# Odd batch entries keep the four 32-token blocks of a chunk in reverse order

### Which function is being tuned?

```python
alpha = sigmoid(alpha_logit)                       # (heads, 64)
def step(h, qkv):                                  # over the 1024 tokens
    q, k, v = qkv
    h = alpha[None, :, :, None] * h + k[..., :, None] * v[..., None, :]
    return h, einsum('bhi,bhij->bhj', q, h)
o = o * silu(xn @ Wg.T + bg)
x = layernorm(2 * x + o @ WO.T + bO)
x = layernorm(x + shared(x) + sum of the top 2 of 8 experts(x))
```

### What was edited?

For odd b, the tokens of a chunk lie on the partitions with their four blocks of 32 in reverse order (tokens 96 to 127 first), while the order inside a block stays. x is loaded, and the result stored, in five pieces instead of one: one for the two even entries, and one for each of the four blocks of the odd entries. The score product of block a of an odd entry then takes its keys from partitions 96 - 32a on and writes the columns 0 to 128 - 32a. The decay tables of q and of kbar and the mask get a second, reversed version. At the start this needs a second spread tile, eight more transposes and more copies. Three tiles of the second stage share the memory of the state.

```diff
+        def rows_between(sp, sbuf, dram, to_dram, tells):
+            sbuf = sbuf.rearrange("p (i r) d -> p r i d", r=2)
+            dram = dram.rearrange("p (i r d) -> p r i d", i=NB // 2, r=2)
+            pairs = [(sbuf[:, 0], dram[:, 0])]
+            for a in range(NBL):
+                here, there = slice(BL * a, BL * a + BL), slice(P - BL * a - BL, P - BL * a)
+                pairs.append((sbuf[here, 1], dram[there, 1]))
+            for s, d in pairs:
+                sp.dma_start(*((d, s) if to_dram else (s, d))).then_inc(tells, 16)
...
-            sp.dma_start(flat(x_in), x[0]).then_inc(x_loaded, 16)
+            rows_between(sp, x_in[:], x[0], False, x_loaded)
...
-                        keys = slice(BL * a, BL * a + BL)
+                        first_key = P - BL - BL * a if b % 2 else BL * a
+                        keys = slice(first_key, first_key + BL)
+                        queries = slice(0, P - BL * a) if b % 2 else slice(BL * a, P)
...
-                            last = pe.matmul(ps_a[h][keys, b, BL * a:P], kd[rows, u, b, keys], qd[a][rows, u, b, :],
+                            last = pe.matmul(ps_a[h][keys, b, queries], kd[rows, u, b, keys], qd[a][rows, u, b, :],
...
-                    decay = q_decay[:, p, 0:P - BL * a].unsqueeze(1).to_broadcast([P, NB, P - BL * a])
-                    last = pool.tensor_tensor(qd[a][:, u], q_sb[:, u, :, BL * a:P], decay, ALU.mult)
+                    width = P - BL * a
+                    decay = q_flat[:, 2 * P * p:2 * P * p + 2 * (P + BL * a)].rearrange("p (r w) -> p r w", r=2)[:, :, 0:width]
+                    queries = q_sb[:, u].rearrange("p (i r) t -> p i (r t)", r=2)[:, :, BL * a:2 * P - BL * a]
+                    last = pool.tensor_tensor(qd[a][:, u].rearrange("p (i r) w -> p i r w", r=2),
+                                              queries.rearrange("p i (r w) -> p i r w", r=2),
+                                              decay.unsqueeze(1).to_broadcast([P, NB // 2, 2, width]), ALU.mult)
...
+            then(dve.tensor_copy(q_tables[:, :, P:2 * P].rearrange("p n (a t) -> p n a t", a=NBL),
+                                 q_decay.rearrange("p n (a t) -> p n a t", a=NBL)[:, :, ::-1, :]))
             dve.nop().then_inc(tables_done, 1)
...
+            dve.tensor_copy(spread[0], to_end[:].unsqueeze(3).to_broadcast([P, NP, NBL, BL]))
+            dve.tensor_copy(spread[1], to_end[:, :, ::-1].unsqueeze(3).to_broadcast([P, NP, NBL, BL])).then_inc(spread_done, 1)
...
-                sp.dma_start(out[g], fin[:, u].rearrange("p b d -> p (b d)")).then_inc(stored[u], 16)
+                rows_between(sp, fin[:, u], out[g], True, stored[u])
```

More of the change, by code:

```diff
@@ L81, in attention_and_experts @@
         maskf = sb("maskf", [P, P])
-        mask = sb("mask", [P, P], I32)
+        mask = sb("mask", [P, 2, P], I32)
+        maskr = sb("maskr", [P, P])
         iota8 = sb("iota8", [P, NEXP])
@@ L94, in attention_and_experts @@
         k_decay = sb("k_decay", [P, NP, BL])
-        q_decay = sb("q_decay", [P, NP, P])
-        kbar_decay = sb("kbar_decay", [P, NP, P])
+        q_flat = sb("q_flat", [P, NP * 2 * P + 2 * (P - BL)])
+        q_tables = q_flat[:, 0:NP * 2 * P].rearrange("p (n w) -> p n w", n=NP)
+        q_decay = q_tables[:, :, 0:P]
+        kbar_decay = sb("kbar_decay", [P, NP, 2, P])
         to_end = sb("to_end", [P, NP, NBL])
@@ L105, in attention_and_experts @@
         kbar, v_sb, og = (sb(n, [P, 2, NB, P]) for n in ("kbar", "v_sb", "og"))
-        spread = og[:].rearrange("p u b (a t) -> p (u b) a t", a=NBL)
         att = sb("att", [P, 2, NB, P])
+        spread = [t[:].rearrange("p u b (a t) -> p (u b) a t", a=NBL) for t in (og, att)]
         z, x1T = sb("z", [P, NB, P]), sb("x1T", [P, NB, P])
@@ L151, in attention_and_experts @@
         qd_done, kd_done = sem("qd_done"), sem("kd_done")
-        spread_done, spread_T = sem("spread_done"), sem("spread_T")
+        spread_done, spread_T, spread_read = sem("spread_done"), sem("spread_T"), sem("spread_read")
         kT_ready, kbar_done = sem("kT_ready"), sem("kbar_done")
@@ L183, in attention_and_experts @@
         block = phase.enter_context(nc.Block())
+        def rows_between(sp, sbuf, dram, to_dram, tells):
[7 more added lines that the diff above has]
+                sp.dma_start(*((d, s) if to_dram else (s, d))).then_inc(tells, 16)
+        PIECES = 16 * (1 + NBL)
         @block.sync
@@ L199, in residual @@
                 sp.wait_ge(z_done, g)
-                sp.dma_start(flat(x_res), x[g]).then_inc(xres_loaded, 16)
+                rows_between(sp, x_res[:], x[g], False, xres_loaded)
             def save(g):
@@ L208, in group @@
                 sp.wait_ge(xhat_done, g + 1)
-                sp.dma_start(flat(x_in), x[g + 1]).then_inc(x_loaded, 16)
+                rows_between(sp, x_in[:], x[g + 1], False, x_loaded)
                 save(g)
@@ L316, in _ @@
             pe.wait_ge(spread_done, 1)
-            for p in range(NP):
-                last = pe.transpose((ps_o, ps_y)[p // NB][:, p % NB, :], spread[:, p].rearrange("p a t -> p (a t)"), ident[:])
+            for r in range(2):
+                for p in range(NP):
+                    last = pe.transpose((ps_t, ps_s, ps_o, ps_y)[2 * r + p // NB][:, p % NB, :],
+                                        spread[r][:, p].rearrange("p a t -> p (a t)"), ident[:])
             last.then_inc(spread_T, 1)
+            pe.wait_ge(spread_read, 1)
             def ranks(i):
@@ L554, in group @@
                     if p == 2:
-                        pool.wait_ge(xres_loaded, 16 * g + 16)
+                        pool.wait_ge(xres_loaded, PIECES * (g + 1))
                         pool.wait_ge(z_done, g)
@@ L592, in x_statistics @@
             def x_statistics(i):
-                dve.wait_ge(x_loaded, 16 * i + 16)
+                dve.wait_ge(x_loaded, PIECES * (i + 1))
                 statistics(x_in, bst, x_parts)
@@ L606, in k_transposed @@
                 dve.wait_ge(kT_ready, n + 1)
-                dve.tensor_tensor(kbar[:, u], ps_t[:], kbar_decay[:, p, :].unsqueeze(1).to_broadcast([P, NB, P]),
-                                  ALU.mult).then_inc(kbar_done, 1)
+                dve.tensor_tensor(kbar[:, u].rearrange("p (i r) t -> p i r t", r=2), ps_t[:].rearrange("p (i r) t -> p i r t", r=2),
+                                  kbar_decay[:, p].unsqueeze(1).to_broadcast([P, NB // 2, 2, P]), ALU.mult).then_inc(kbar_done, 1)
             def v_biased(n, p, u):
@@ L614, in v_biased @@
                                   ALU.add).then_inc(v_done, 1)
+            for a in range(NBL):
+                if a > 0:
+                    dve.memset(maskr[BL * a:BL * a + BL, 0:BL * a], -1.0)
+                if a < NBL - 1:
+                    dve.memset(maskr[BL * a:BL * a + BL, BL * a + BL:P], 0.0)
             for i in range(2):
@@ L624, in _ @@
             dve.wait_ge(pool_tables, 1)
-            then(dve.tensor_copy(mask[:], maskf[:]))
             dve.wait_ge(pool_tables, 2)
@@ L648, in _ @@
             then(dve.tensor_copy(to_end[:, :, 3], pw[:, 5, 0]))
+            dve.tensor_copy(spread[0], to_end[:].unsqueeze(3).to_broadcast([P, NP, NBL, BL]))
+            dve.tensor_copy(spread[1], to_end[:, :, ::-1].unsqueeze(3).to_broadcast([P, NP, NBL, BL])).then_inc(spread_done, 1)
             dve.wait_ge(small_loaded, 16 * len(small))
+            k_decayed(0, 0, 0)
             dve.wait_ge(consts, ALL_CONSTS)
-            dve.tensor_copy(spread, to_end[:].unsqueeze(3).to_broadcast([P, NP, NBL, BL])).then_inc(spread_done, 1)
-            k_decayed(0, 0, 0)
             v_biased(0, 0, 0)
             dve.wait_ge(spread_T, 1)
-            then(dve.tensor_copy(kbar_decay[:, 0:NB], ps_o[:]))
-            then(dve.tensor_copy(kbar_decay[:, NB:NP], ps_y[:]))
+            for r, banks in enumerate(((ps_t, ps_s), (ps_o, ps_y))):
+                then(dve.tensor_copy(kbar_decay[:, 0:NB, r], banks[0][:]))
+                then(dve.tensor_copy(kbar_decay[:, NB:NP, r], banks[1][:]))
+                dve.nop().then_inc(spread_read, 1)
+            for a in range(NBL):
+                here = slice(BL * a, BL * a + BL)
+                dve.tensor_copy(mask[here, 1, here], maskf[here, here])
+                if a > 0:
+                    dve.tensor_copy(mask[here, 1, 0:BL * a], maskr[here, 0:BL * a])
+                if a < NBL - 1:
+                    dve.tensor_copy(mask[here, 1, BL * a + BL:P], maskr[here, BL * a + BL:P])
+            then(dve.tensor_copy(mask[:, 0], maskf[:]))
             def best(i):
@@ L771, in masks @@
                         for h in range(2):
-                            dve.tensor_tensor(att[:, h].bitcast(I32), ps_a[h][:].bitcast(I32),
-                                              mask[:].unsqueeze(1).to_broadcast([P, NB, P]), ALU.bitwise_and)\
+                            dve.tensor_tensor(att[:, h].bitcast(I32).rearrange("p (i r) t -> p i r t", r=2),
```

(11 more changed lines are left out.)

### What does the profiler show before the change?

The page is one execution under the profiler, slowest core; times in us unless marked ns, Lnnn a source line. Parts: engine busy times, 40 slices in busy tenths (PEclk is TensorE's granted clock), DMA queues, the critical chain, the costliest instruction groups (busy, mean ns, idle before and its releaser), DMA issues. The chain is left out here.

```text
span 1647.7 us, 46884 instructions
## 1 busy us (share of the span) xinstructions
PE 1533.7 (93%) x18603; PEld 1082.6 (66%) x18603; DVE 961.9 (58%) x2432; ACT 408.8 (25%) x903; POOL 866.9 (53%) x1051
## 2 busy tenths in 40 slices
PE   5999999999999999999999999999935999999896
PEld 3777677777777677777777777777732656565454
DVE  6656566666656566666656566666652333333487
ACT  1121212122221212121221222222212444444221
POOL 6445555555555554555555554655551445444465
PEclk9999999999999999999999999999966999999998
DMA  5000000000010000001000000001021222222354
GB/s 186 2 21 12 25 12 24 16 21 28 13 29 12 24 13 23 15 21 34 7 29 12 24 15 21 15 21 34 7 80 47 66 69 66 68 68 64 99 179 147
DMA packets 58036, 68.90 MB, mean 42 GB/s; under 512 B 10176, under 2 KB 42306, under 8 KB 57568
## 3 DMA queue, kind: packets, MB, share of 16 engines
q1 hardware_dynamic: 48480, 46.16, 9.1%
q0 software_dynamic: 8480, 17.13, 3.2%
q10 hardware_dynamic: 864, 2.63, 0.5%
HBM read 37.74 MB, written 28.66 MB: 40 GB/s over the span
## 5 line engine op out<-in xcount | busy, mean ns | idle before, releaser
L486 POOL TENSOR_TENSOR qd<-q_sb,q_decay 128x512 f32<-128x512 f32 (+3 forms) x516 | 430.3, 865 | 392.0 <-ACT q_sb L419 386.2
L419 ACT ACTIVATE q_sb<-ps_qg,bq_sb 128x512 f32<-128x512 f32 x129 | 88.6, 687 | 652.0 <-PE ps_qg L243 652.0
L1019 POOL DMA_INDIRECT y_dram<-ye,xs x136 | 133.6, 982 | 167.6 <-DVE ye L1008 157.8
L772 DVE TENSOR_TENSOR att<-ps_a,mask 128x512 int32<-128x512 int32 x256 | 164.5, 684 | 46.0 <-PE ps_a L269 46.0
L783 DVE SCALAR_TENSOR_TENSOR state<-state,pw,ps_s 64x256 f32<-64x256 f32 x256 | 122.6, 479 | 103.6 <-PE ps_s L287 101.5
L252 PEld LDWEIGHTS ps_kv<-wv_sb,xnT 128*128 128x128 f32 x1032 | 124.9, 191 | 88.0 <-DVE kd L601 88.0
L613 DVE TENSOR_TENSOR v_sb<-ps_kv,bv_sb 128x512 f32<-128x512 f32 x129 | 89.0, 690 | 142.5 <-PE ps_kv L252 142.5
L539 POOL DMA_INDIRECT xs_dram<-erows,slot x128 | 126.3, 987 | 68.6 <-issue 34.6
L252 PE MATMUL ps_kv<-wv_sb,xnT 128*128 128x128 f32 x1032 | 145.8, 284 | 1.1 <-DVE kd L601 1.0
L304 PE MATMUL ps_y<-wo_sb,og 128*128 128x128 f32 x1024 | 146.6, 286 | 0.0
L243 PE MATMUL ps_qg<-xnT,wq_sb 128*128 128x512 f32 x258 | 144.5, 642 | 1.0 <-issue 1.0
(11 more groups left out here) (177 smaller groups left out, 2174.7 us busy)
## 6 DMA issues: line engine op xcount, KB each, us to landing
xs<-xs_dram SPq DMA_DIRECT2D x144, 66.0 KB, 1.8
state<-y_dram SPq DMA_DIRECT2D x16, 512.0 KB, 3.8
x_in<-x SPq DMA_DIRECT2D x17, 256.0 KB, 3.4
x_res<-x SPq DMA_DIRECT2D x16, 256.0 KB, 3.4
x_dram<-erows SPq DMA_DIRECT2D x16, 256.0 KB, 2.8
kbar<-x_dram SPq DMA_DIRECT2D x16, 256.0 KB, 4.0
out<-v_sb SPq DMA_DIRECT2D x16, 256.0 KB, 2.2
xs_dram<-pad SPq DMA_DIRECT2D x39, 66.0 KB, 1.8
```

The lines of the kernel that those rows point to most:

```text
L486: last = pool.tensor_tensor(qd[a][:, u], q_sb[:, u, :, BL * a:P], decay, ALU.mult)
L772: dve.tensor_tensor(att[:, h].bitcast(I32), ps_a[h][:].bitcast(I32), mask[:].unsqueeze(1).to_broadcast([P, NB, P]), ALU.bitwise_and)\
L1019: pool.indirect_dma_start(out=y_dram, out_offset=bass.IndirectOffsetOnAxis(xs[:, v, P:P + 1].bitcast(U32), 0), in_=ye[:, v, :], in_offset= ...
```

### How long did it take before?

| what | value |
|---|---|
| median of 3 runs | 1648.44 us (1644.05 to 1649.09) |
| the profiled execution | 1649.58 us, span 1647.7 us |
| busy share of the span: TensorE, its weight loads | 93%, 66% |
| busy share: VectorE, ScalarE, GpSimd | 58%, 25%, 53% |
| 70 to 1200 us (attention): TensorE busy | 1119.77 us of 1130, granted clock 1.00 |
| 1540 to 1647 us (third stage): TensorE, VectorE, GpSimd busy | 89.56, 78.10, 60.09 us of 107 |
| 70 to 1200 us: wait of TensorE at line 261 for the decayed queries of GpSimd | 10.2 us, 16 times |

### What did the forecast say?

The prediction took TensorE to set the attention stage's pace and the fullest tile column to bound its score block. It summed 1648 - 43 (scores) + 3 (GpSimd wait) + 6 (start) + 13 (store) = 1627 us, between 1606 and 1656 us.

### Did it help?

The edit cost 1.8% of the run time.

The changed kernel takes 1678.26 us (median of 5 runs, 1675.07 to 1678.99), the kernel before 1648.44 us beside it (1644.05 to 1649.30). The ratio is 1.0183, with a 95% interval from 1.0167 to 1.0199: slower by 30 us, where 21 us less had been forecast. The profiled executions lie 25.5 us apart: 1675.07 us with a span of 1673.2 us, against 1649.58 us and 1647.7 us. The first is the fastest run of its kernel and the second a slow one of its own, so some 4 us of the 30 can't be placed in a stage.

The account below looks back on a forecast made before the run.

Parts of the forecast that it names:

- the saving in the scores: Attention steps: the score block, bound by its fullest tile column, saves 0.29 to 0.37 us a step, 43 us in all.
- the store in five pieces: Last stage: five pieces instead of one add about 1.6 us, eight times with the tail: 13 us.
- The start: Ahead of the first step: a second spread copy, a reversed decay table and two more table evacuations cost about 6 us.
- The wait for GpSimd: Attention steps with scatters: the wait for GpSimd may grow by about 3 us.
- GpSimd's multiplies keep their time: GpSimd: its multiplies keep their element counts, with no cost of their own in the sum.
- The strongest way to the other side: Score block: held by 64 weight loads and issues, 15.5 ns each; nothing saved, about 1668 us; slower had chance 0.16.

### Why was the prediction wrong?

**The step that failed is the saving in the scores.** The prediction read the score block as bound by its fullest tile column and let its time fall with the columns there, from 1024 to 640: 0.29 to 0.37 us a step, 43 us in all. Measured are 0.06 us a step (0.99 to 0.93 us), and 5.4 us over the stretch of the steps: 38 of the 51 us by which the forecast of 1627 us missed. The reading of the kernel before was not the error: its fullest tile column has eight passes of 0.109 us in a row, 0.87 of 0.99 us. The error was to take the time under that limit for free. With every product of the changed kernel cut to 32 columns, the block still took 0.68 us; with a quarter of the passes left out, 0.82 us. In all of these the first 32 of a block's weight loads start early, within 0.32 us, and where the first products are full wide the 34th or 35th comes only at 0.435 us. With the block cut in two halves, one on either side of a projection, a half took 0.44 us with the reversed blocks and 0.56 us without, so that the balance is worth 0.23 us a step there. So most of the gain is lost in the second half of a block of 32 products. Why the 34th or 35th load comes at 0.435 us was not settled, and stays open.

The Trainium skill, "TensorE: Matmul & The Clock Gate", section "Architectural detail: the array is 16× 32×32, not 1× 128×128", gives TensorE a queue of 64 entries, out of which it can pull weight loads ahead of the running products. 64 entries are 32 passes of a load and a product, and the trace agrees as far as it goes: 32 to 34 loads start early, the rest late. That the queue is the cause is argued from this number, not shown.

**The main cause of the measured time is the store in five pieces.** The prediction named it, and put it at 13 us with the tail: one chain that comes round once in two groups, four more issues at 0.34 to 0.43 us. The stage lost 23.0 us (103.9 to 126.9 us). An issue takes 0.6 us and not 0.4; and four of them, 2.55 us, ahead of the last piece, which lands 1.9 us after its own issue begins, and then 2.9 us of VectorE, make another loop the longest, the one by which the output buffer comes free. Each group pays that: 7.41 us instead of 6.12 us. The same loop with one piece would be about 5.1 us, an estimate from 2.2 us to the landing and the same 2.9 us. With the store put back to one piece, and all else as changed, the kernel took 1654.16 us, and 1653.43 us with two pieces; those have the same runs of 512 bytes as the five, so it is the number of issues. The five pieces cost 22 to 24 of the 30 us.

The Trainium skill, "DMA: Bandwidth & Descriptors", section "Issuing engines are not separate DMA queues", says that the time to initiate a DMA is usually small beside the DMA itself. Here the trace differs: a piece takes 0.6 us to issue and lands 1.9 us after its issue begins, and five in a row take 3.15 us, and the measurement decides.

**The start** was put at 6 us and cost 8.8 us in the profile, and 10.7 and 11.4 us in the profiles of the kernels with the store in one and in two pieces, whose start is the same. The copies were counted; two things were not: small copies of VectorE that grew from 0.17 to 1.28 and 0.97 us beside a product of GpSimd, and the clock of TensorE, which fell to 0.50 after it had waited 2.9 us for the decayed keys, so that twice as many transposes took four times as long (0.87 us for eight before, 3.6 us for sixteen).

**The wait for GpSimd** in the scatter steps did not grow by 3 us: it is 9.6 us after 10.2 us. That GpSimd's multiplies keep their time held: 865 ns on average in both.

The strongest way to the other side was that the block is held by its 64 weight loads and issues, so that nothing is saved and the costs alone give about 1668 us (they add up to 1670). It came nearer to the measured 1678 us than the forecast did, but in part by luck: with the same 64 loads and narrow products the block fell to 0.68 us, so the loads one by one didn't hold it, and the costs were larger than the 22 us that it used. A slower kernel had been given a chance of 0.16.

### What carries over to other kernels?

A limit that explains the time of a block is worth only its distance to the next limit: before counting what a relief saves, cut the relieved quantity to almost nothing in one run and see what time is left. When a transfer is cut into pieces, count its issues as serial time on the queue that issues it, and then look again for the longest loop, the buffer's return included, since it may no longer be the one that the profile of before shows. One-off work at the start can cost more than its instructions: here copies of 0.17 us grew to 1.28 us beside GpSimd, and TensorE, which waited for them, ran at half its clock afterwards.

### What did the runs show of the hardware that was not expected?

- The first 32 weight loads of a score block of 64x32 tiles start within 0.25 us, in bursts of 5 to 7 ns, but the 34th or 35th at 0.435 us in three kernels with different tile loads, and from there the loads of one product about every 18 to 22 ns.
- Issuing a DMA on SyncE took 0.34 us for 128 rows of 2 KB, and 0.57 to 0.65 us for the pieces of two runs of 512 bytes a row, of which those of 32 rows have an eighth of the bytes.
- The same two score halves, 32 passes each, took 0.56 us each where one tile column got all wide products, and 0.44 us where they were spread.
- A VectorE copy of 128x8 float32 took 0.17 us alone, and 1.28, 0.97 and 1.25 us where it began beside a GpSimd product of 1.26, 1.00 and 1.27 us; each ended 0.03 us behind that product.
